# A graph layer's ordinary beats in another order: edge products and two spreads ahead of the first totals, scores ahead of the third sums

## The edit

In ordinary beats TensorE issues the edge products and the spreads of quarters 0 and 1 and the turn of quarter 2 ahead of the first total; the last spread comes ahead of the third total. VectorE makes the scores before the sums of quarter 2 instead of after them. ScalarE takes the exponentials before it makes the next group's one-hot matrices of quarter 2. Beats that scan keep their order on all engines.

```diff
@@ scalar, beat(b)
                     hot(b.a + 1, 1)
-                    hot(b.a + 1, 2)
+                    if b.scans:
+                        hot(b.a + 1, 2)
                     if b.starts:
                         if b.residual:
                             gathered(act, b.a)
                         act.wait_ge(chain, 3 * b.a + 3)
                         nc.scalar.activation(w_bank, gap[:, :, :], ACT.Exp, scale=-1.0)
                         nc.scalar.activation(ring[:, b.a % RING, :, FEAT:HW], gap[:, :, :], ACT.Exp, scale=-1.0).then_inc(ex_ready, 1)
+                    if not b.scans:
+                        hot(b.a + 1, 2)
@@ vector, beat(b), ordinary
                         sums(b.before, 1)
                         if ranks:
                             rank_scan(b.bucket, 1)
-                        sums(b.before, 2)
                         if b.starts:
                             scores(b)
+                        sums(b.before, 2)
                         if ranks:
                             rank_keep(b.bucket, 1)
                         sums(b.before, 3)
@@ tensor, beat(b), ordinary
                         turn(b, 0)
                         turn(b, 1)
+                        products(b)
                         spread(b, 0)
+                        spread(b, 1)
+                        turn(b, 2)
                         total(b, 0)
-                        turn(b, 2)
-                        spread(b, 1)
-                        total(b, 1)
-                        products(b)
                         turn(b, 3)
                         spread(b, 2)
+                        total(b, 1)
+                        spread(b, 3)
                         total(b, 2)
-                        spread(b, 3)
                         total(b, 3)
```

## What the kernel has to compute

```python
h = (node_embeddings @ W_node.T).reshape(n, H, D)          # H = 8 heads, D = 16
ef = (edge_features @ W_edge.T).reshape(-1, H, D)
score = s_node_src[src] + s_node_dst[dst] + jnp.einsum('ehd,hd->eh', ef, a_edge)
score = _leaky_relu(score)
seg_max = jnp.maximum(jax.ops.segment_max(score, dst, num_segments=n), 0.0)
exp_s = jnp.exp(score - seg_max[dst])
denom = jax.ops.segment_sum(exp_s, dst, num_segments=n)
w = exp_s / (denom[dst] + 1e-09)
out = jax.ops.segment_sum(h[src] * w[:, :, None], dst, num_segments=n)
return jax.nn.elu(out).reshape(n, H * D)
...
x = _layernorm(x + _L0_gnn_ref(x, edge_attr_16, ...), axis=-1)
x = _layernorm(x + _L1_gnn_ref(x, edge_attr_128, edge_index_t), axis=-1)
```

## The kernel as it stood

| | before |
|---|---|
| time, median of 3 runs | 3541.78 us (3537.19 to 3546.25) |
| time of the profiled execution | 3542.84 us, its span 3541.1 us |
| TensorE matmul busy | 1878.8 us (53%) |
| VectorE busy | 1958.3 us (55%) |
| ScalarE busy | 1023.4 us (29%) |
| GpSimd busy | 2421.1 us (68%) |
| mean granted clock of TensorE | 0.683 |

### One profiled run, no edit

One profiled execution on the slowest core, in us unless ns is written; L12 is line 12 of the kernel. 1 busy time (PEld: TensorE's weight loads), 2 busy tenths in 40 slices (PEclk: granted clock), 3 DMA queues, 4 the chain that ended last, 5 costly groups with the idle time before them and its releaser, 6 DMA issues. The chain is left out here.

```text
span 3541.1 us, 51764 instructions
## 1 busy us (share of the span) xinstructions
PE 1878.8 (53%) x9969; PEld 1721.2 (49%) x9970; DVE 1958.3 (55%) x4937; ACT 1023.4 (29%) x2896; POOL 2421.1 (68%) x2502
## 2 busy tenths in 40 slices
PE   4177777777777824343333343322565555555552
PEld 3166777777776823332232332322555555555552
DVE  3877767777767673222222222224666666666676
ACT  0045445444444630000000000002333333343331
POOL 0777777776767205777777777777777777777772
PEclk7567667776666856556666655666767777777876
DMA  3333333333333118666666565565656656656653
GB/s 88 72 71 71 71 71 69 68 70 66 70 67 68 28 48 210 158 164 162 156 166 160 157 167 157 155 128 156 161 153 163 167 153 165 166 154 165 167 138 85
DMA packets 693439, 436.55 MB, mean 123 GB/s; under 512 B 187156, under 2 KB 651310, under 8 KB 693166
## 3 DMA queue, kind: packets, MB, share of 16 engines
q1 hardware_dynamic: 610578, 258.30, 31.0%
q0 software_dynamic: 79872, 173.96, 18.2%
q10 hardware_dynamic: 2716, 1.37, 0.1%
HBM read 355.41 MB, written 77.99 MB: 122 GB/s over the span
## 5 line engine op out<-in xcount | busy, mean ns | idle before, releaser
L780 POOL DMA_INDIRECT ring<-h_rows,src_idx x784 | 756.1, 964 | 273.5 <-issue 233.4
L1595 POOL DMA_INDIRECT rows_by_src<-cross,idx_s x784 | 759.3, 968 | 265.9 <-issue 231.7
L1779 POOL DMA_INDIRECT got_rows<-x_rows,src_idx x784 | 765.5, 976 | 244.5 <-issue 235.3
L1694 PE MATMUL bank<-acc_odd,OT_s 128*128 x1664 | 375.4, 395 | 677.0 <-issue 581.1
L1694 PEld LDWEIGHTS bank<-acc_odd,OT_s 128*128 128x128 f32 x1664 | 324.6, 278 | 727.9 <-issue 721.6
L1872 PE MATMUL bank<-got_rows,O_c 128*128 128x128 f32 x1664 | 345.9, 373 | 498.6 <-DVE got_rows L1847 475.4
L1872 PEld LDWEIGHTS bank<-got_rows,O_c 128*128 128x128 f32 x1664 | 300.4, 271 | 540.5 <-DVE got_rows L1847 469.0
L1837 DVE TENSOR_TENSOR acc<-acc,bank 128x128 f32 x1664 | 465.0, 288 | 175.2 <-issue 118.7
L1671 DVE TENSOR_TENSOR cross<-ea_s,bank 128x512 f32<-128x512 f32 x208 | 143.1, 688 | 741.8 <-DMA rows_by_src<-cross,idx_s 659.0
L1791 ACT ACTIVATE OS_c<-const,nrel_c 128x128 f32<-128x128 f32 x832 | 263.3, 387 | 711.1 <-DVE nrel_c L1810 711.1
L1216 PE MATMUL bank<-ring,O_b 128*128 128x136 f32 x1664 | 349.5, 369 | 89.4 <-DVE ring L1109 80.9
(11 more groups left out here) (278 smaller groups left out, 2222.6 us busy)
## 6 DMA issues: line engine op xcount, KB each, us to landing
srow<-rows_by_src SPq DMA_DIRECT2D x98, 576.0 KB
dstR<-in_dst SPq DMA_DIRECT2D x98, 512.0 KB, 7.9
ea_s<-in_ea SPq DMA_DIRECT2D x98, 512.0 KB, 11.8
ea_c<-in_ea SPq DMA_DIRECT2D x98, 512.0 KB
ring<-h_rows,src_idx POOLq DMA_INDIRECT x784
rows_by_src<-cross,idx_s POOLq DMA_INDIRECT x784, 4.1
got_rows<-x_rows,src_idx POOLq DMA_INDIRECT x784
ef<-in_ea SPq DMA_DIRECT2D x49, 128.0 KB
```

The lines of the kernel that those rows point to most:

```text
L780: nc.gpsimd.indirect_dma_start(ring[:, x % RING, s, :], None, m.H, bass.IndirectOffsetOnAxis(ap=at, axis=0)).then_inc(rows_in[x % RING], 16)
L1595: nc.gpsimd.indirect_dma_start(m.S, bass.IndirectOffsetOnAxis(ap=at, axis=0), cross[:, k, s, :], None).then_inc(put[k][q], 16)
L1694: last = nc.tensor.matmul(bank[q][:, u * P:(u + 1) * P], OT[:, k, QUAD * q + u, :], m.x1[:, bass.ds(blocks[u], 1), :].rearrange("p b f -> ...
L1779: nc.gpsimd.indirect_dma_start(got_rows[:, k, s, :], None, m.X1, bass.IndirectOffsetOnAxis(ap=at, axis=0)).then_inc(got[k][q], 16)
```

## On the chip

Run time went up by 0.62%.

| | before | after |
|---|---|---|
| time, median of 17 runs each | 3539.84 us (3534.26 to 3553.43) | 3563.93 us (3548.22 to 3572.89) |
| ratio, 95% interval | | 1.0062 [1.0048, 1.0076] |
| span of the profiled execution | 3541.1 us | 3561.8 us |
| TensorE matmul busy | 1878.8 us | 1956.0 us |
| VectorE busy | 1958.3 us | 1961.4 us |

A forecast was written before the change was run, and what follows sets the result against it. The attention stage was taken as bound by its compute chain, 86 us per four beats against 80 of gathers. About 35 us of GpSimd's wait plus 5 at the end took 3542 to 3502, put at 3507, range 3484 to 3539.

The forecast's parts named there:

- Three beats of four lose some 2.5 us: First layer's attention stage: filling TensorE's 3.8 us wait shortens each ordinary beat from 17.5 us to an estimated 15.
- the forecast 79: Attention stage: four beats, one scanning and three ordinary, take some 79 us instead of 86, level with the gathers.
- The gathers become the pace: Attention stage: with faster compute, GpSimd's gathers, 80 us per four beats, set the pace; about 35 us of waiting go.
- the first step: Attention stage: filling TensorE's 3.8 us wait before the first total takes ordinary beats from 17.5 to 15 us.
- The last five beats lose 1 us each: Behind the last gather, 78 us to the stage's end: an estimated 1 us less per beat, another 5 us.
- The way to the other side: Ordinary beats: third sums behind the scores delay TensorE's last two totals; 0.5 us in 39 beats, 3561 us; slower 0.09.

## Review

### Why the prediction was wrong

The main cause: in the last seven ordinary beats of the stage there was nothing to be filled. In six of them TensorE stood for the weighing for at most 0.3 us before its first total, so the second spread and the third turn, put ahead of that total, stood in the way (the seventh beat has totals alone). The first total came 4.8 us after the weighing began, in the mean of the six, where it had come after 1.4, and VectorE, which has no ranking left to do there, waited 51.7 us for totals instead of 31.4 (from the 45th weighing to the last sum). These seven beats (from the 46th weighing to the last sum) took 116.3 us instead of 96.0, and the span of the whole kernel grew by 20.7.

With the new order in those seven beats alone the kernel took 3560.74 us, ratio 1.0058 [1.0035, 1.0081], which is nearly the whole loss (1.0062 [1.0048, 1.0076]); with the old order in those beats alone it took 3550.94, ratio 1.0013 [0.9994, 1.0032], and they took 96.0 us again. So it is shown that the new order in these beats makes the loss.

Inside it no single move carries it: with VectorE's scores and ScalarE's exponentials put back and TensorE's new order kept, the seven beats took 109.0 us, and with the second spread and the third turn put back behind the first total, but the scores still ahead of the third sums, 107.4. Either part taken back alone thus gave 7.3 or 8.9 of the 20.3 us. How much of either is the place of the work and how much TensorE's lower clock in these beats (0.66 instead of 0.79) is not shown.

Point by point:

- *Three beats of four lose some 2.5 us, because TensorE's wait of 3.8 us before the first total is filled.* This is the step that failed. The wait was filled (TensorE's wait for the weighing fell from 80.9 to 9.1 us in the stage), but the 3.8 us were read from one beat and given to all. Of the three intervals that open with an ordinary beat it stood in the second alone, 4.0 us in the mean of 11; in the third TensorE had waited 0.9 us, and behind a scan not at all. Behind a scan the first total had come 2.1 us after the weighing began, held by TensorE's own queue, and with the change it came after 5.2: that interval grew from 20.6 to 22.4 us. The second fell from 17.0 to 15.9 and the third stayed (17.1 and 17.2), although its first total now came 4.4 us after the weighing began instead of 1.3. With the interval of the scan, 31.5 and now 30.6, the four took 86.1 us instead of 86.2, not the forecast 79. That the beat behind the scan is what took the gain back was shown by leaving the old order there and in the last beats: the kernel took 3520.93 us, ratio 0.9947 [0.993, 0.9963]. Against the kernel that differs only in the eleven beats behind a scan (1.0013), those cost about 0.7%.
- *The gathers become the pace, and 35 of GpSimd's 49 us of waiting go.* This hung on the first step. The wait was 52.8 us, and the last gather started at 1189.2 instead of 1190.1. As a mechanism it has one run for it: with the old order behind scans and in the last beats the four intervals fell to 84.4 us and the wait to 30.9.
- *The last five beats lose 1 us each.* They grew instead, by 20.3 us in seven beats, some 2.9 us each. The reason is the main cause above. The work between two totals had cost little before: a total may start only when VectorE has read the sums of the quarter ahead, and turns and spreads stood in that gap. Ahead of the first total they stand in a place of their own. This last step is read from the code and fits TensorE's waits for the sums in the last part (none before, 7.4 us after); no run isolates it.
- *The way to the other side: the scores ahead of the third sums hold the last totals.* This exists and was rated too low in the last beats. TensorE's wait for VectorE's sums (`acc_odd`) rose from 5.2 to 64.5 us; with TensorE's order alone, and the scores put back behind the third sums, it was 19.1 us and the kernel took 3554.64, ratio 1.0033 [1.0013, 1.0054]. So the scores are about half of the loss, though the intervals of the two ratios touch. The forecast let them cost 0.5 us in each of 39 beats. Of the 64.5 us, 57.1 stood in fact from 200 to 1150 us, where four intervals took 86.1 us with the scores moved and 86.3 without; the loss stood in the last seven beats (116.3 against 109.0 us).
- *What was not forecast at all: TensorE's clock.* From 200 to 1150 us the busy time of the same work rose from 721 to 777 us, at a granted clock of 0.67 instead of 0.70, and in the last part from 99.0 to 120.9 us, at 0.66 instead of 0.79. Nor is it one profile: the mean clock of the whole execution was 0.673 (0.665 to 0.679) over the 17 runs of the kernel after and 0.685 (0.674 to 0.690) over 19 runs of the kernel before. In the long part this did not decide: with the old order behind scans the clock was 0.67 too, with a busy time of 780 us, and the kernel was faster than before.

  In the last part it did weigh: TensorE's idle there hardly changed (16 us before, 18 after, as window less busy time), so the growth is nearly all time in which it worked, at the lower clock. Part of that was inherited from the beats ahead. The first interval of the last part has the same order in both kernels, and took 23.1 us at 0.62 instead of 18.8 at 0.78; with the old order put back in the last seven beats it took 23.1 at 0.62 again, and with the old order behind scans too 18.5 at 0.83. In the seven beats behind it the clock went with their own order: 0.79, 0.77 and 0.79 with the old one (before, in those beats alone, there and behind scans), where each took 96.0 us, and 0.66 and 0.72 with the new one (everywhere, in those beats alone), where they took 116.3 and 114.6 us.

  The clock does not explain all of it: in the kernel before at nearly full clock (1172 to 1180 us, 0.98) the starts behind a turn and a spread follow after 0.44 and 0.81 us, so two spreads and a turn, begun 0.9 us after the weighing, let me estimate the first total at 3.0 us even there, against 1.4. No run held the clock still, so the size of its share stays open.

The Trainium skill's page "PSUM — Partial Sum Buffer", section "Engine vs sequencer instructions", says that matmuls start and complete in program order. The trace agrees: with the new order in the last seven beats alone, one beat's first total started behind both spreads and the turn (1.38, 1.56 and 1.09 us), 5.1 us after the weighing began, although its rows had been weighed after 1.2.

The Trainium skill's page "TensorE: Matmul & The Clock Gate", section "Why this matters for your kernels", advises to leave no long idle gaps between bursts of matmuls, so that the throughput does not drop mid-kernel. By that rule the change should have helped: from 200 to 1150 us TensorE's idle fell from 229 to 173 us (950 less the busy time), and its gaps of over 3 us from 30 to 15. Measured was a lower mean clock, 0.67 instead of 0.70, and the measurement decides.

### What to carry to other kernels

Work moved ahead of an operation that waits is free only in the beats in which it does wait: list that wait beat by beat, the beats behind a special one and the draining ones at the end apart, before multiplying one beat's idle time. Look also at what the moved work leaves behind, since an item between two steps of a ping-pong may have cost nothing there. A change that helps in some beats and harms in others can come out slower as a whole and faster when it is kept out of the latter, as here (1.0062 everywhere, 0.9947 without the beats behind a scan and the last ones).

### What the runs showed of the hardware that was not expected

TensorE's granted clock fell without an idle gap just ahead of it. In the last part of the kernel after it stood at full (1.00, the level of 2.4 GHz) from 1198 us, with the engine busy for 1.99 of 2 us, and fell to 0.50 (1.2 GHz) within the next 2 us, of which the engine was busy for 1.91. The next wait, 0.58 us, came behind the fall:

```profile
1198.00:1200.00 2.00, 1.99 (x18) 1.79 (x17) 0.46 (x2) 1.71 (x6) 0.00 (x0) 1.00 0.04 4
1200.00:1202.00 2.00, 1.91 (x11) 1.79 (x12) 1.45 (x6) 1.90 (x5) 0.00 (x0) 0.85 0.13 20
1202.00:1204.00 2.00, 1.42 (x8) 1.12 (x6) 1.28 (x5) 1.08 (x4) 0.00 (x0) 0.50 0.05 4
1204.00:1206.00 2.00, 2.00 (x9) 2.00 (x10) 0.98 (x4) 1.34 (x4) 0.00 (x0) 0.50 0.06 6
```

Filling idle time of TensorE gave nothing back over 950 us of the stage: the window held the same count of matmuls (4078 records before, 4076 after) with 55 us less idle, since they kept the engine busy for 55 us more.
